# h of later groups turned by DMA, and a new order of TensorE and ScalarE from the gram products to the first z

## What was changed

h of groups 1 to 15 is written by ScalarE twice, in float32 and as its high half in float16; GpSimd subtracts for the low half, and a transposing DMA moves both halves of an item to where the products read them. There are two such buffers now. h of group 0 is still turned by TensorE. The scale of h is 1 and no longer 2^8; its statistics are taken for two items at a time. The largest weights are found by a transpose, a VectorE maximum and a product with ones, no longer by GpSimd. Ahead of the loop TensorE and ScalarE take their work in a new order. The diff, cut to its core (semaphore names, tiles, VectorE's part of the halved statistics and changed waits of a line or two are left out):

```diff
+            def turn_h(g, slot):
+
+                items = g * GB - GB
+                wait(sp, s["v_ps"], items)
+                for b in range(GB):
+                    sp.wait_ge(s["hl_ready"], items + (b + 1))
+                    sp.dma_start_transpose(hT[slot][:, :, b, :], h_parts[:, b, :]).then_inc(s["hT_in"], 16)
...
             load_x(2, 0)
+            turn_h(1, 1)
             load_x(3, 1)
-            with sp.Fori(0, NG // 2 - 2) as j:
-                for t in (1, 2):
-                    store(j * 2 + (t - 1))
-                    load_x(j * 2 + (t + 3), (t + 1) % 2)
-            store(NG - 4)
-            store(NG - 3)
-            store(NG - 2)
+            for g in range(1, NG):
+                store(g - 1)
+                if g + 1 < NG:
+                    turn_h(g + 1, (g + 1) % 2)
+                if g + 3 < NG:
+                    load_x(g + 3, (g + 1) % 2)
...
-            pool.wait_ge(s["magn_ready"], 5)
-            pool.wait_ge(s["magn_x"], 1)
-            pool.partition_all_reduce(magn_all[:], magn[:], P, ABSMAX).then_inc(s["magn_all_ready"], 1)
-            pool.wait_ge(s["magn_all_ready"], 1)
-            pool.tensor_scalar(magn_all[:], magn_all[:], 1e-30, None, ALU.max).then_inc(s["magn_guarded"], 1)
...
-            pool.wait_ge(s["vo_magn_ready"], 1)
-            pool.partition_all_reduce(vo_magn[:, 1:2], vo_magn[:, 0:1], P, ABSMAX).then_inc(s["vo_magn_all"], 1)
-            pool.wait_ge(s["vo_magn_all"], 1)
-            pool.tensor_scalar(vo_magn[:, 1:2], vo_magn[:, 1:2], 1e-30, None, ALU.max).then_inc(s["vo_guarded"], 1)
...
+            def low_h(g, slot, b):
+                pool.wait_ge(s["hh_ready"], g * GB - GB + (b + 1))
+                pool.tensor_tensor(h_l[:, b, :], h[slot][:, b, :], h_h[:, b, :], ALU.subtract).then_inc(s["hl_ready"], 1)
...
+            pe.wait_ge(s["magn_ready"], 5)
+            pe.wait_ge(s["magn_x"], 1)
+            pe.transpose(bank[4][0:8, 0:P], magn[:], ident[:]).then_inc(s["magn_all_ready"], 1)
...
             for c in range(NC):
                 gram(c, range(2, KB), first=(c == 0), last=(c == NC - 1))
-                if c == 10:
+                if c == 1:
+
+                    pe.wait_ge(s["magn_root"], 2)
+                    pe.matmul(bank[4][:, 0:8], ones[0:8, :], magn_diag[:], start=True,
+                              stop=True).then_inc(s["magn_all_ready"], 1)
...
                                adj_h[:], adj_l[:], start=True, stop=True)
                 mm.then_inc(s["xw_ps"], 1)
 
-            pe.wait_ge(s["adj_l_ready"], 1)
-            pe.wait_ge(s["x_l_ready"], 1)
-            project_x(0, 0, first_x_h, first_x_l)
             finish_diagonal(2)
             finish_diagonal(3)
-            project_x(0, 1, first_x_h, first_x_l)
             pe.wait_ge(s["S_ready"], 6)
             turn(bank[7][:, P:2 * P], 2, 3).then_inc(s["S_turned"], 1)
-            for b in range(2, KB):
-                pe.wait_ge(s["S_ready"], 4 + b)
-                project_x(0, b, first_x_h, first_x_l)
+
+
+            def first_project(b):
+                pe.wait_ge(s["adj_l_ready"], 1)
+                pe.wait_ge(s["x_l_ready"], 1)
+                pe.wait_ge(s["S_ready"], 7)
+                project_x(0, b, first_x_h, first_x_l, first_bank[b])
+
...
-            h_bank = [bank[4], bank[5], bank[7], bank[6]]
-
-            def turn_h(g, slot, b):
-
-                pe.wait_ge(s["h_ready"], g * GB + (b + 1))
-                if b == 3:
-                    wait(pe, s["kT_l_ready"], g)
+            def first_turn(b):
+
+                pe.wait_ge(s["h_ready"], b + 1)
                 for k in range(KB):
-                    mm = pe.transpose(h_bank[b][:, k * P:(k + 1) * P], h[slot][:, b, k * P:(k + 1) * P], ident[:])
+                    mm = pe.transpose(bank[b][:, k * P:(k + 1) * P], h[0][:, b, k * P:(k + 1) * P], ident[:])
                 mm.then_inc(s["hT_ps"], 1)
...
-                pe.wait_ge(s["hT_l_ready"], g * GB + GB)
-
                 if isinstance(g, int) and g == 0:
-                    project_z(g, 1, (s["mixed"], 0), s["zg_ps"])
+                    pe.wait_ge(s["hT_l_ready"], GB)
                 else:
-                    project_z(g, 1, (s["y2_ready"], g * GB - GB), s["zg_ps"])
+                    pe.wait_ge(s["hT_in"], g * TURNED)
+
+                if isinstance(g, int) and g == 0:
+                    project_z(g, slot, 1, (s["hT_l_ready"], 0), s["zg_ps"])
+                else:
+                    project_z(g, slot, 1, (s["y2_ready"], g * GB - GB), s["zg_ps"])
...
                 if has_next:
-                    turn_h(g + 1, 1 - slot, 0)
-                    turn_h(g + 1, 1 - slot, 1)
-                    values(g, 3, False)
-                    turn_h(g + 1, 1 - slot, 2)
-                    turn_h(g + 1, 1 - slot, 3)
+                    values(g, slot, 3, False)
                 pe.wait_ge(s["kT_l_ready"], g + 1)
                 for b in range(GB):
                     weighted(g, b)
...
             turn_weight(1, 0)
             turn_weight(1, 1)
             vo_product(0)
             less_high(1, 0)
             less_high(1, 1)
+            first_project(0)
+            first_project(1)
             turn_weight(1, 2)
             turn_weight(1, 3)
+            pe.wait_ge(s["S_ready"], 8)
+            degrees(range(0, 2))
+            first_project(2)
+            first_project(3)
             vo_product(1)
             less_high(1, 2)
             less_high(1, 3)
             vo_product(2)
-            vo_product(3)
+            for d in range(KB):
+                upper_product(1, d)
             turn_weight(0, 0)
             turn_weight(0, 1)
-            upper_product(1, 0)
+            degrees(range(2, KB))
             less_high(0, 0)
             less_high(0, 1)
-            upper_product(1, 1)
-            turn_weight(0, 2)
-            turn_weight(0, 3)
-            upper_product(1, 2)
-            less_high(0, 2)
-            less_high(0, 3)
-            upper_product(1, 3)
-
-            for i in range(KB):
-                pe.wait_ge(s["A_ready"], i + 1)
-                for k in range(KB):
-
-                    mm = pe.matmul(bank[7][:, k:k + 1], A[:, i, k * P:(k + 1) * P], ones[:, 0:1],
-                                   start=(i == 0 and k == 0), stop=(i == KB - 1 and k == KB - 1),
-                                   skip_group_check=True)
-            mm.then_inc(s["deg_ps"], 1)
-            upper_product(0, 0)
 
             pe.wait_ge(s["dinv_ready"], 1)
             for k in range(KB):
                 mm = pe.transpose(bank[6][:, k * P:(k + 1) * P], dinv_rep[:, k, :], ident[:])
             mm.then_inc(s["dinv_ps"], 1)
-            upper_product(0, 1)
-            upper_product(0, 2)
-
-            pe.wait_ge(s["u_out"], OUT_OF_ROW[-1])
+            vo_product(3)
+
             for k in range(KB):
                 for b in range(2):
                     mix_nodes(0, b, range(k, k + 1))
-            for b in range(2, GB):
-                mix_nodes(0, b)
+            pe.wait_ge(s["vo_magn_ready"], KB)
+            pe.transpose(bank[7][0:KB, 0:P], vo_magn[:, 0:KB], ident[:]).then_inc(s["vo_turned"], 1)
+            turn_weight(0, 2)
+            turn_weight(0, 3)
+            mix_nodes(0, 2)
+            less_high(0, 2)
+            less_high(0, 3)
+            pe.wait_ge(s["vo_steps"], 3)
+            pe.matmul(bank[7][:, 0:KB], ones[0:KB, :], vo_diag[:], start=True, stop=True).then_inc(s["vo_turned"], 1)
+            mix_nodes(0, 3)
+            upper_product(0, 0)
+            first_turn(0)
+            first_turn(1)
+            upper_product(0, 1)
+            first_turn(2)
+            first_turn(3)
+            upper_product(0, 2)
             upper_product(0, 3)
...
+            turned_high(1, 0)
+            turned_high(1, 1)
+            deviation(1)
+            turned_low(1, 0)
+            turned_low(1, 1)
+            first_xw_high(0)
+            first_xw_high(1)
+            turned_high(1, 2)
+            turned_high(1, 3)
+            first_xw_high(2)
+            first_xw_high(3)
+            vo_out(0)
+            turned_low(1, 2)
+            turned_low(1, 3)
+            vo_out(1)
+            vo_out(2)
+            for d in range(KB):
+                upper_out(1, d)
+            turned_high(0, 0)
+            turned_high(0, 1)
             act.wait_ge(s["deg_in"], 1)
             act.activation(deg_t[:], deg_m[:], ACT.Sqrt).then_inc(s["deg_root"], 1)
-            for d in range(KB):
-                upper_out(1, d)
-            upper_high(1)
-            act.wait_ge(s["vo_guarded"], 1)
-            act.activation(vo_scale[:, 0:1], vo_magn[:, 1:2], ACT.Sqrt).then_inc(s["vo_root"], 1)
-            upper_out(0, 0)
-            upper_out(0, 1)
+            turned_low(0, 0)
+            turned_low(0, 1)
+            vo_out(3)
 
             for i in range(KB):
...
-            act.wait_ge(s["small_in"], 64)
```

(202 more changed lines are left out.)

142 lines of the change are left out of this document (61 added, 81 removed).

## What the kernel has to compute

```python
# layer 0: one graph over the 512 nodes, from all 64 items
x_norm = xn / norm(xn)                         # xn[node, item, row]
mean_sim = einsum('nbl,mbl->nm', x_norm, x_norm) / B      # the gram products
# the 153 nearest of each node are kept as A; An = dinv * A * dinv
out = einsum('sd,sbl->dbl', An, xn @ adj) + bias
h = layernorm(x + out)
# layer 1: for each item two graphs over its 128 rows
z_l = h @ W_lang.T;  z_g = h @ W_grav.T;  v = h @ W_V.T
K = w_l * K_l(z_l z_l^T) + (1 - w_l) * K_g(exp(-|z_g - z_g'|^2)) # masked, rows normed
x = layernorm(h + (K @ v) @ W_O.T)
```

## Baseline

| | |
|---|---|
| median of 3 runs | 1006.07 us (1005.92 to 1007.0) |
| profiled execution: its time, its span | 1006.74 us, 1005.0 us |
| TensorE busy, share of the span | 949.8 us, 95% |
| VectorE busy | 752.5 us, 75% |
| ScalarE busy | 508.4 us, 51% |
| GpSimd busy | 243.0 us, 24% |
| TensorE busy from 375 to 945 us | 567.70 of 570 us |
| TensorE busy from 146 to 250 us | 91.02 of 104 us |

### One profiled run, no edit

One profiled execution on the slowest core, in us unless ns is written; L12 is line 12 of the kernel. 1 busy time (PEld: TensorE's weight loads), 2 busy tenths in 40 slices (PEclk: granted clock), 3 DMA queues, 4 the chain that ended last, 5 costly groups with the idle time before them and its releaser, 6 DMA issues.

```text
span 1005.0 us, 18996 instructions
## 1 busy us (share of the span) xinstructions
PE 949.8 (95%) x7092; PEld 572.1 (57%) x7092; DVE 752.5 (75%) x1623; ACT 508.4 (51%) x871; POOL 243.0 (24%) x340
## 2 busy tenths in 40 slices
PE   4999969969999999999999999999999999999994
PEld 3777865635555555555555555565656465646451
DVE  5787468446878778787878787777878787877776
ACT  6787636464545454545454545454544445453531
POOL 3777262252020303030303030303030303030301
PEclk9999979999999999999999999999999999999997
DMA  6555020110111111111101020202011111101011
GB/s 253 196 185 193 15 85 4 40 42 1 43 43 43 43 42 42 42 44 40 55 28 69 15 83 0 83 15 69 31 52 42 42 42 42 42 0 42 0 43 42
DMA packets 22496, 56.06 MB, mean 56 GB/s; under 512 B 1344, under 2 KB 1472, under 8 KB 20416
## 3 DMA queue, kind: packets, MB, share of 16 engines
q1 hardware_dynamic: 22464, 55.65, 15.1%
HBM read 38.86 MB, written 16.78 MB: 55 GB/s over the span
## 4 chain that ended last, share of the span: by engine, by line
PE 80%; DVE 7%; ACT 7%; issue 3%; POOL 1%; DMA 1%; DVEq 0%; ACTq 0%; POOLq 0%
PE bank L253 13%; PE bank L255 12%; PE bank L254 12%; PE pair L253 9%; PE pair L255 9%; PE pair L254 9%; DVE arena L1238 4%; ACT arena L991 3%; PE bank L670 3%; PE bank L512 2%; PE bank L518 1%; PE bank L519 1%; POOL arena L388 1%; DMA arena<-in_x 1%; PE bank L722 1%
## 5 line engine op out<-in xcount | busy, mean ns | idle before, releaser
L253 PE MATMUL bank<-arena 128*128 128x512 f16 (+1 forms) x1056 | 292.5, 301 | 4.6 <-DVE arena L1687 1.7
L255 PE MATMUL bank<-arena 128*128 128x512 f16 (+1 forms) x1056 | 292.2, 301 | 0.0
L254 PE MATMUL bank<-arena 128*128 128x512 f16 (+1 forms) x1056 | 292.1, 301 | 0.0
L253 PE MATMUL pair<-arena 128*128 128x512 f16 (+1 forms) x400 | 150.9, 378 | 0.0
L254 PE MATMUL pair<-arena 128*128 128x512 f16 (+1 forms) x400 | 150.4, 376 | 0.0
L255 PE MATMUL pair<-arena 128*128 128x512 f16 (+1 forms) x400 | 150.4, 376 | 0.0
L253 PEld LDWEIGHTS bank<-arena 128*128 128x128 f16 x1056 | 103.4, 98 | 65.1 <-issue 6.7
L444 POOL TENSOR_TENSOR sq_parts<-cf,zero 128x4 bf16<-128x4 f32 x16 | 3.4, 211 | 565.2 <-DVE cf L1619 565.2
L255 PEld LDWEIGHTS bank<-arena 128*128 128x128 f16 x1056 | 103.5, 98 | 63.5 <-issue 1.1
L254 PEld LDWEIGHTS bank<-arena 128*128 128x128 f16 x1056 | 103.5, 98 | 51.7 <-issue 0.7
L1090 ACT ACTIVATE arena<-bank 128x512 f16<-128x512 f32 x64 | 38.1, 597 | 135.3 <-PE bank L255 135.3
(11 more groups left out here) (310 smaller groups left out, 1951.4 us busy)
## 6 DMA issues: line engine op xcount, KB each, us to landing
arena<-in_x SPq DMA_DIRECT2D x33, 1024.0 KB, 5.1
out_dram<-arena SPq DMA_DIRECT2D x15, 1024.0 KB, 4.2
arena<-in_w_grav_t SPq DMA_DIRECT2D x1, 1024.0 KB, 7.2
arena<-in_w_lang_t SPq DMA_DIRECT2D x1, 1024.0 KB, 5.3
arena<-in_w_v SPq DMA_DIRECT2D x1, 1024.0 KB, 8.0
arena<-in_w_o_t SPq DMA_DIRECT2D x1, 1024.0 KB, 7.7
out_dram<-arena SPq DMA_DIRECT2D x4, 256.0 KB, 2.3
adj_sb<-in_adj SPq DMA_DIRECT2D x1, 64.0 KB, 14.0
```

The source lines that it names most:

```text
L253: pe.matmul(dst, ah, bh, start=start, stop=False)
L254: pe.matmul(dst, ah, bl, start=False, stop=False)
L255: return pe.matmul(dst, al, bh, start=False, stop=stop)
```

## A guess before measuring

The prediction took TensorE to bound the loop over sixteen groups, with waits on chains of other engines ahead of it. It summed 1006 - 18 (loop) - 13 (ahead of it) = 975 us, between 958 and 1003.

## Measured

Change in run time: -3.2%.

| | before | changed |
|---|---|---|
| median, us (range) | 1006.0 (1005.23 to 1007.0) | 974.83 (971.59 to 975.82) |
| ratio of the times, 95% interval | | 0.9684 (0.9668 to 0.97) |
| span of the profiled execution, us | 1005.0 | 974.1 |
| TensorE busy, us | 949.8 | 927.9 |
| GpSimd busy, us | 243.0 | 311.9 |

The account below looks back on a forecast made before the run.

Parts of the forecast that it names:

- the loop's term: In the fifteen later groups: 1.2 us of each 1.7 us of turns is kept, 18 us in all.
- the other term: Ahead of the loop: the new order fills part of 13.5 us of TensorE's waits and shrinks others, 13 us in all.
- the turns hold TensorE 1.7 us a group: In the loop: sixteen turns of h hold TensorE 1.7 us in each later group, 26 us over fifteen groups.
- the turning transfer sets the start of the next z: At each group's end: allowing 3 us for a transfer, the next z could start near 314.4 instead of 315.67.
- a last subtraction near 311 us: At a group's end: GpSimd's last subtraction for the low half of h was placed near 311 us.
- the 314.4 of the forecast: At a group's end: the time in us near which the next z could start, instead of 315.67.
- the way to the other side: In the loop: transfers run one after another, each group starts 5 us later, 1066 us; slower had chance 0.19.
- The forecast's spacing of 4 us between transfers: In the slower case: four turning transfers at some 4 us each from about 304.5 us, the last landing near 320.5.
- the diagonals ahead of the first x product bring earlier picks: Ahead of the loop: gram rows complete without the 8.3 us wait for GpSimd, so the second pair's picks start earlier.
- not all of the waits ahead of the loop can be filled: Ahead of the loop: not all of 13.5 us can be filled, since new waits for ScalarE arise.
- The 13 us: Ahead of the loop: the gain counted in all, including some shorter waits near the first z that shrink.
- the maxima through TensorE help: Ahead of the loop: the maxima no longer pass through GpSimd; no size of its own was given.

## Review

### Why the prediction came out as it did

The measured time is 974.83 us, and 975 was forecast, with the two terms near their marks: 18 us for the loop (19.4 measured) and 13 us ahead of it (12.7 measured). One step behind the loop's term was wrong, one behind the other term named the wrong engine, and both sizes came near in part by luck.

**The main cause.** TensorE bounds the loop, and the turns of h left its stream. With the turns alone put back the kernel took 991.59 us, and its fifteen later groups 729.9 us, as long as before the change (729.8); without them they took 710.4. The rest is the work ahead of the loop, in its new order and with the maxima off GpSimd: with the turns put back 14.6 us of the gain are left (1006.22 to 991.59), and TensorE's waits there shrank from 21.2 to 8.0 us.

**That the turns hold TensorE 1.7 us a group** was right. With the remaining wait removed, by letting ScalarE and VectorE take k ahead of two values, each group became 1.70 us shorter than before.

**That the turning transfer sets the start of the next z, and that 0.5 us of each 1.7 are lost to it,** was the step that missed. The size was near (0.45 us lost), the place was not. In the changed kernel no z waits for a transfer: in the group shown the last subtraction ends 3.9 us ahead of the first z, and a transfer lands in 3.2 us. TensorE waits a step earlier, for the low half of k, in every group but the last with some 0.44 us. With only the order of ScalarE and VectorE changed so that k goes first, the fifteen groups took 704.3 instead of 710.4 us, the kernel 966.84 us, and all that came back at a transfer was one wait of 0.4 us. That the size was near is luck: a last subtraction near 311 us and 3 us for the transfer make 314.0 and not the 314.4 of the forecast, and at 314.0 nearly the whole 1.7 us would have been kept. The 0.4 us between them rest on no row, and a wait of another kind took their place.

Two things make that wait. ScalarE's second activations of h come ahead of k in its queue: the low half of k is ready 3.38 us after TensorE starts turning k in most groups, and 2.12 us with the turns put back, where there are no second activations. And the turns themselves had stood between the turning of k and the weighted sums: before the change the low half took 3.05 us, which was hidden, since the sums came 4.77 us after the turning (308.25 to 313.02 us). Without the 1.74 us of turns 3.03 us are left. The prediction counted ScalarE's added work only as part of the way to h; it should have asked what else stands behind it in ScalarE's queue, and what the turns had been hiding.

**That the transfers could come late and cost 5 us a group** was named as the way to the other side, and it is near. What avoided it is that each is issued as soon as its item is ready. With all four issued after the last item, nothing else changed, the kernel took 1051.41 us (measured once): 3.4 us of waiting a group, and 5.2 us of period, as the granted clock stood between 0.50 and 0.67 in the 4 us behind 14 of the 15 waits. The forecast's spacing of 4 us between transfers was too long; in a row they take 1.34 us each in the queue. The Trainium skill, "DMA: Bandwidth & Descriptors", section "Rules for kernel authors", says to issue a DMA early, compute, and wait on its semaphore late. The trace agrees: 974.83 us with the early issue, 1051.41 with the late one.

**That the diagonals ahead of the first x product bring earlier picks** was right, but it is only a part of what was gained ahead of the loop. Done alone in the old kernel it gave 3 us: the last pick came 5.3 us earlier, TensorE reached the degrees only 3.6 us earlier, because it was busy with products of weights that the old order put first. In the changed kernel some of that work stands behind the degrees (a product of the values' and the output weights, two turns of a weight), and VectorE stands 1.6 us for the degrees instead of 9.4; other products fill the wait for the first h (5.2 us before, 1.1 after).

**That not all of the waits ahead of the loop can be filled, since new ones for ScalarE arise,** named the wrong engine. The waits that grew are those for VectorE's picks and what follows from them, from 1.1 to 5.5 us; all others fell together from 20.1 to 2.5. The 13 us were a count that was not added up from terms, so it is in part luck that it met the balance of the two. It is also not sharp: TensorE's turn of k in the first group came 12.7 us earlier in the changed kernel's profile and 14.5 to 15.8 us earlier in three other kernels with the same order ahead of the loop.

**That the maxima through TensorE help** had no price of its own. With GpSimd's all-reduce put back VectorE stood 2.54 us instead of 0.27 in the first picks, but its last pick came only 1.2 us later, and the profiled span was 1.4 us longer. The time was 977.24 us, 2.4 above 974.83, and the intervals overlap; so some 1.5 us are likely, not settled. Moving x of group 1 ahead of other work of ScalarE, alone in the old kernel, gave 1.9 to 2.6 us. What the filling of the wait for the first h gives by itself was not run; it is read from the waits.

### What to carry to other kernels

When work leaves the engine that bounds a loop, ask for every engine that takes it over what stands behind it in that engine's queue, not only when the moved work itself is done: here the loss came from a small copy that had to wait behind the new activations. Ask too what the removed work had been hiding: the 1.74 us of turns had covered the way to k. Transfers stayed hidden here because each was issued as its piece was ready; issued late, 3.4 us of waiting cost 5.2 us a group, with the granted clock down behind the wait. An earlier input helps only if the engine that needs it is not still busy with something that could come later, so look at who arrived last at each meeting point before moving one of the two.

### What the runs showed of the hardware

- A turning DMA of 128 by 1024 float16 elements (256 KB) within on-chip memory took 1.34 us in the queue when four were issued in a row, and its median from issue to landing was 3.2 us (3.3 with four in a row), against 2.4 us for a plain store of 256 KB. The sixty transfers moved 15.7 MB in 63,360 packets (differences of the queue's totals, 71.38 - 55.65 MB and 85,824 - 22,464), about 250 bytes each.
- After TensorE had stood for 3.3 us its matmuls came 0.43 us apart for most of 4 us, with a mean granted clock of 0.59 there, and then 0.22 us apart: 1.2 and 2.4 GHz are the two levels. The Trainium skill, "TensorE: Matmul & The Clock Gate", section "What's actually happening", says that the throttled state is the default and that activity releases it; the trace agrees, as the clock rose again once the matmuls ran without a pause.
- GpSimd's all-reduce over partitions of 8 columns has a row of 0.39 us in the profile, but GpSimd's next row starts only 7.4 to 7.9 us after it began. What follows there takes the all-reduce's result, so here the length of the row does not tell its cost; the next row's start bounds it.
- The same order ahead of the loop brought the first group's turn of k between 243.3 and 246.4 us in four executions, with the granted clock between 170 and 180 us at 0.67 to 0.83. A difference of 3 us ahead of the loop is within what one profile can vary.
